# Re-timed hand-overs between the passes of a four-pass transformer kernel

## The edit

- `leave` and `wait_ended` drop GpSimd and SyncE; instead the other engines wait for the semaphore of the added residual tiles.
- Pass 1 loads tiles 4 and 5 of pass 2 in its last step and its GpSimd makes their parameters; their statistics go ahead of the last residual additions on VectorE.
- Pass 2 prepares tiles 4 to 7 of pass 3 in its last step, as every other step prepares four tiles. Pass 3 no longer prepares them.
- Pass 3 begins with 20 groups of projections instead of 24 and 4 transposes; V of tiles 2 and 3 goes into slots 4 and 5 of its first step.
- Six of the 12 weight conversions are issued in steps 2 to 7 of pass 1, the other six one a step in pass 3.
- At the start of the kernel VectorE, not ScalarE, evicts the transposes of tiles 0 to 3.
- In pass 2, `act_xn` of the second tile of a step moves from the middle of the k groups to behind them.

```diff
-        self.s_end = {e: new(f"end_{e}") for e in ("pe", "act", "dve", "pool", "sp")}
+        self.s_end = {e: new(f"end_{e}") for e in ("pe", "act", "dve")}
...
@@ Stream.wait_ended
-        for name in ("pe", "act", "dve", "pool", "sp"):
+        for name in ("pe", "act", "dve"):
             if name != me:
                 e.wait_ge(self.s_end[name], k)
+        if me != "pool":
+            e.wait_ge(self.s_ap, 8 * NSTRIPE * k)
...
@@ L0Attn.sp
             self.sp_x_again(e, n + 1)
+            if s == NSTRIPE - 1:
+                self.next.sp_x(e, 4)
+                self.next.sp_x(e, 5)
@@ L0Attn.pool
             if 1 <= s <= 6:
                 self.next.pool_weight(e, s - 1)
+            if s >= 2:
+                self.next.next.next.pool_convert(e, s - 2)
...
         self.pool_params_out(e, n - 1)
+        for t in (4, 5):
+            self.next.pool_params_in(e, t)
         self.pool_store(e, n - 2)
         self.pool_store(e, n - 1)
@@ L0Attn.dve
         for t in range(TPS):
             self.dve_stats_in(e, t)
+            if t >= 2:
+                self.dve_xT(e, t - 2, self.ring.bank(("x", t - 2)))
+        for t in (2, 3):
+            self.dve_xT(e, t, self.ring.bank(("x", t)))
@@ L0Ffn.order, pe, act, dve, pool, and the like in sp
-            n, more = 4 * s + 8, s + 2 <= NSTRIPE
+            n, more = 4 * s + 8, s + 2 <= NSTRIPE + 1
@@ L0Ffn.pool
-        for t in range(TPS):
-            self.pool_params_in(e, 4 + t)
+        for t in (6, 7):
+            self.pool_params_in(e, t)
@@ L0Ffn.act
-                if more and s >= 1 and co in (1, 4):
-                    self.act_xn(e, n + 8 + co // 4)
+                if more and s >= 1 and co == 1:
+                    self.act_xn(e, n + 8)
...
             if more and s >= 1:
+                self.act_xn(e, n + 9)
                 self.act_xn(e, n + 10)
@@ L0Ffn.dve
+        self.dve_stats_in(e, 4)
+        self.dve_stats_in(e, 5)
         self.prev.dve_final(e, last - 1)
         e.wait_ge(self.s_mu[1], 16)
         self.dve_mix_k(e, 0, 0, NCH)
         self.prev.dve_final(e, last)
         self.st.leave(e, "dve")
-        self.dve_stats_in(e, 4)
-        self.dve_stats_in(e, 5)
         self.dve_carry(e, 1)
@@ L1Attn.slot_dense, and the like in pe and act
         if j in (4, 5):
-            return [self.g_w(s - 1, j - 2, eh) for eh in range(2)] if s >= 1 else []
+            return [self.g_w(s - 1, j - 2, eh) if s >= 1 else
+                    self.g_v(0, j - 2, eh) for eh in range(2)]
@@ L1Attn.sp
-        for n in range(4, 8):
-            self.sp_x(e, n)
         for r in range(4):
             self.sp_swap(e, 0, r)
@@ L1Attn.pool
-        for n in range(4, 8):
-            self.pool_params_in(e, n)
         self.st.wait_ended(e, "pool", self.k)
...
             if s < 6:
-                for i in (2 * s, 2 * s + 1):
-                    self.next.pool_convert(e, i, self.s_cv)
+                self.next.pool_convert(e, 6 + s)
@@ L1Attn.act
             for co in range(4 * half, 4 * half + 4):
                 self.act_raw(e, 0, 2 * half, co, self.g_q(0, co))
-                if not half:
-                    self.act_xn(e, 4 + co)
-                elif co == 5:
-                    self.act_xT(e, 7, self.ring.bank(("x", 7)))
...
@@ L1Attn.dve
-        for n in range(4, 8):
-            self.dve_stats_in(e, n)
         e.wait_ge(self.prev.s_rmm, 8 * NSTRIPE)
@@ build_program
                 p.pool(e)
-                st.leave(e, "pool")
...
                 p.sp(e)
-                st.leave(e, "sp")
```

More of the change, by code:

```diff
@@ L230, in pe_xT, with dve_xT @@
         self.pe_tr(e, bank, st.xn[g % st.NXN]).then_inc(st.s_tp, 1)
+    def dve_xT(self, e, n, bank):
+        st, g = self.st, self.N0 + n
+        e.wait_ge(st.s_tp, g + 1)
+        e.tensor_copy(self.x_cols(n),
+                      bank.bitcast(BF16).rearrange("p (c w) -> p c w", c=NCH)
+                      ).then_inc(st.s_T, 1)
     def act_xT(self, e, n, bank):
@@ L674, in act @@
             self.act_xn(e, t)
-            self.act_x(e, t)
         for s in range(NSTRIPE):
@@ L844, in act_wait_xnT @@
             e.wait_ge(self.s_xk, 8 * (u - 1))
-            e.wait_ge(self.s_carry, u)
+            e.wait_ge(self.s_carry, min(u, NSTRIPE))
     def sp_mu(self, e):
@@ L851, in sp @@
     def sp(self, e):
-        for n in range(4, 10):
+        for n in range(6, 10):
             self.sp_x(e, n)
@@ L856, in sp @@
             self.sp_x_again(e, n)
-            if s + 2 <= NSTRIPE:
+            if s + 2 <= NSTRIPE + 1:
                 self.sp_x(e, n + 10)
@@ L860, in sp @@
             self.sp_x_again(e, n + 1)
-            if s + 3 <= NSTRIPE:
+            if s + 3 <= NSTRIPE + 1:
                 self.sp_x(e, n + 12)
@@ L879, in pool @@
     def pool(self, e):
-        for t in range(TPS):
-            self.pool_params_in(e, 4 + t)
+        for t in (6, 7):
+            self.pool_params_in(e, t)
         for s in range(NSTRIPE):
-            n, more = 4 * s, s + 2 <= NSTRIPE
+            n, more = 4 * s, s + 2 <= NSTRIPE + 1
             if more:
@@ L912, in pe_first_banks_read @@
     def pe_first_banks_read(self, e):
[L915 to L919, removed]
+        nb = len(self.pj)
+        for b in range(4):
+            e.wait_ge(*[w for i, w in enumerate(self.ring.read) if i % nb == b][-1])
     def pe_psum_read(self, e):
-        e.wait_ge(self.s_T, self.N0 + 4 * NSTRIPE + 4)
+        e.wait_ge(self.s_T, self.N0 + 4 * NSTRIPE + 8)
         e.wait_ge(self.s_out, 8 * NSTRIPE)
@@ L1161, in dve @@
         for s in range(NSTRIPE):
-            nxt, more, n = s + 1 < NSTRIPE, s + 2 <= NSTRIPE, 4 * s
+            nxt, more, n = s + 1 < NSTRIPE, s + 2 <= NSTRIPE + 1, 4 * s
             if more:
@@ L1227, in __init__ @@
         self.s_nrm = n("out_normed")
-        self.s_th, self.s_cv = n("tanh"), n("weights_converted")
+        self.s_th = n("tanh")
         self.s_otp, self.s_ofm = n("o_transposed"), n("ofm")
@@ L1234, in dense_start @@
     def dense_start(s):
-        return 0 if s < 0 else 24 if s == 0 else 52 + 32 * (s - 1)
+        return 0 if s < 0 else 20 + 32 * s
     def g_q(self, u, co):
@@ L1240, in g_q @@
             return co + (8 if co >= 4 else 0)
-        return self.dense_start(u - 1) + co + (0 if co < 4 else 8 if u >= 2 else 4)
+        return self.dense_start(u - 1) + co + (0 if co < 4 else 8)
     def g_k(self, u, co):
@@ L1248, in g_v @@
         if u == 0:
-            return 8 + k + (8 if t >= 2 else 0)
-        return self.dense_start(u - 1) + 16 + (4 if u >= 2 else 0) + k + (
-            4 if k >= 4 else 0)
+            return 8 + k + (self.dense_start(0) + 8 - 12 if t >= 2 else 0)
+        return self.dense_start(u - 1) + 20 + k + (4 if k >= 4 else 0)
     def g_batch(self, u, r):
@@ L1267, in g_w @@
             return self.dense_start(last) + 4 + k
-        return self.dense_start(s) + 20 + (4 if s >= 1 else 0) + k
+        return self.dense_start(s) + 24 + k
     def order(self):
-        for g in range(24):
+        for g in range(20):
             yield "d", g
-            if g in (7, 9, 11, 13):
-                yield "x", 4 + (g - 7) // 2
         for s in range(NSTRIPE):
@@ L1403, in pool @@
             if s == NSTRIPE - 1:
-                e.wait_ge(self.s_cv, 16 * 12)
+                e.wait_ge(self.next.s_cv, 16 * 12)
                 e.wait_ge(self.s_mm, self.g_v(s, 3, 1) + 1)
@@ L1568, in pe @@
                 self.pe_qk(e, 0, co, 0, self.g_q(0, co))
-                if half and co == 5:
-                    self.pe_x(e, 7)
             for co in range(4 * half, 4 * half + 4):
@@ L1573, in pe @@
             if not half:
[L1574 to L1577, removed]
-                if not half:
-                    self.pe_x(e, 5 + t)
+                for t in range(2):
+                    for eh in range(2):
+                        self.pe_v(e, 0, t, eh)
         for s in range(NSTRIPE):
@@ L1601, in pe @@
                             self.pe_qk(e, s + 1, co, D, self.g_k(s + 1, co))
-                elif 4 <= j < 6 and s >= 1:
+                elif 4 <= j < 6:
                     for eh in range(2):
-                        self.pe_w(e, s - 1, j - 2, eh)
+                        if s >= 1:
+                            self.pe_w(e, s - 1, j - 2, eh)
+                        else:
+                            self.pe_v(e, 0, j - 2, eh)
                 elif 6 <= j < 10 and nxt:
@@ L1704, in act @@
             if not half:
[L1705 to L1710, removed]
+                for t in range(2):
+                    for eh in range(2):
+                        self.act_v(e, 0, t, eh)
         self.st.wait_ended(e, "act", self.k)
@@ L1727, in act @@
                                      (self.g_k if j >= 2 else self.g_q)(s + 1, co))
-                elif 4 <= j < 6 and s >= 1:
+                elif 4 <= j < 6:
                     for eh in range(2):
-                        self.act_w(e, s - 1, j - 2, eh)
+                        if s >= 1:
```

(8 more changed lines are left out.)

## The program it belongs to

```python
x = x + _layernorm(_L0_attn_ref(_layernorm(x), ...))  # pass 1: (Q K^T * causal) V, no softmax
x = x + _layernorm(_L0_ffn_ref(_layernorm(x), ...))   # pass 2: r * (relu(k)^2 W_v), tokens mixed with the one before
x = x + _layernorm(_L1_attn_ref(_layernorm(x), ...))  # pass 3: rotary, softmax in blocks of 256
x = x + _layernorm(_L1_ffn_ref(_layernorm(x), ...))   # pass 4: silu(gate) * up, hidden 3072, weights int32 / 127

# pass 2, inner
x_prev = jnp.concatenate([jnp.zeros((B, 1, C), x.dtype), x[:, :-1, :]], axis=1)
xr = mu_r * x + (1.0 - mu_r) * x_prev
xk = mu_k * x + (1.0 - mu_k) * x_prev
r = jax.nn.sigmoid(jnp.einsum('btc,dc->btd', xr, W_r))
k_act = jnp.square(jax.nn.relu(jnp.einsum('btc,dc->btd', xk, W_k)))
out = r * jnp.einsum('btc,dc->btd', k_act, W_v)
```

## Baseline

| | before |
|---|---|
| time, median of 3 runs | 2715.6 us (2714.49 to 2716.21) |
| profiled execution, its own time | 2712.76 us |
| its span, slowest core (core 2) | 2711.2 us |
| TensorE busy | 2556.8 us (94%) |
| VectorE, ScalarE, GpSimd busy | 1308.2, 1142.3, 616.7 us |
| share of the chain that ended last: TensorE, DMA, GpSimd, issue | 71%, 9%, 6%, 5% |
| granted TensorE clock, mean of the core | 0.981 |

### Profiler output for the unedited kernel

How to read it: one execution, slowest core, us unless ns; L and a number is a source line. 1 busy time by engine, 2 the same in 40 slices (tenths; PEclk the granted TensorE clock), 3 DMA queues, 4 the chain that set the end, 5 groups by cost and what they waited for, 6 DMA issues and landing times.

```text
span 2711.2 us, 47867 instructions; the slowest of 8 cores (2684.5 to 2711.2 us)
## 1 busy us (share of the span) xinstructions
PE 2556.8 (94%) x16352; PEld 1267.4 (47%) x16352; DVE 1308.2 (48%) x2241; ACT 1142.3 (42%) x1859; POOL 616.7 (23%) x1017
## 2 busy tenths in 40 slices
PE   6999999978999978999999998899999999999998
PEld 3555555533444434555555555344444444444443
DVE  1555555566666625667766775432323232323222
ACT  4444444434555535777776775212121212112110
POOL 2222222213556541122312222310101010100000
PEclk9999999988999999999999999999999999999999
DMA  9433333423554434766677635530101011211101
GB/s 191 106 109 109 108 112 108 122 74 115 164 156 140 148 129 114 129 134 141 141 141 159 133 94 179 195 124 32 63 32 70 24 71 39 78 43 52 47 16 47
DMA packets 99290, 283.80 MB, mean 105 GB/s; under 512 B 9904, under 2 KB 40848, under 8 KB 98864
## 3 DMA queue, kind: packets, MB, share of 16 engines
q0 software_dynamic: 55040, 129.51, 20.6%
q1 hardware_dynamic: 44016, 151.23, 17.9%
HBM read 239.29 MB, written 85.98 MB: 120 GB/s over the span
## 4 chain that ended last, share of the span: by engine, by line
PE 71%; DMA 9%; POOL 6%; issue 5%; DVE 4%; DVEq 3%; ACT 2%; SPq 1%; POOLq 0%; ACTq 0%
PE p_pg L2038 23%; PE p_pd L2076 12%; PE p_pj L482 7%; PE p_pj L1458 4%; PE p_pj L503 4%; PE p_pj L584 4%; DMA c_xl<-xmid 3%; POOL c_xt L318 3%; PE p_pj L1469 3%; PE p_pj L1482 2%; DMA xmid<-c_xt 2%; PE p_pj L223 2%; DMA p_wv<-l0a_wvT 2%; PE p_pj L963 2%; DMA p_swp<-p_raw 1%
## 5 line engine op out<-in xcount | busy, mean ns | idle before, releaser
L2038 PE MATMUL p_pg<-p_xnT,p_wg 128*128 128x512 bf16 x1440 | 341.8, 380 | 9.8 <-ACT p_sl L1998 8.6
L2038 PE MATMUL p_pg<-p_xnT,p_wu 128*128 128x512 bf16 x1440 | 341.0, 380 | 0.0
L2076 PE MATMUL p_pd<-p_wd,p_hact 128*128 128x512 bf16 x1536 | 336.2, 379 | 0.0
L2015 DVE TENSOR_TENSOR p_hact<-p_pg,p_sl 128x512 bf16<-128x512 f32 x180 | 124.4, 691 | 432.1 <-PE p_pg L2038 418.0
L1998 ACT ACTIVATE p_sl<-p_pg 128x512 f32<-128x512 f32 x180 | 107.3, 597 | 492.6 <-PE p_pg L2038 489.7
L186 POOL TENSOR_SCALAR c_ve<-c_mvo 128x1 f32<-128x1 f32 x128 | 53.2, 416 | 1071.8 <-DVE c_mvo L261 1071.1
L175 DVE BATCH_NORM_STATS2 c_sti<-c_xl 128x6 f32<-128x512 f32 x252 | 161.2, 681 | 214.5 <-DMA c_xl<-xmid 108.4
L1458 PE MATMUL p_pj<-p_xnT,p_wqkv 128*128 128x512 bf16 x1024 | 237.8, 387 | 16.2 <-ACT p_raw L1642 15.6
L2076 PEld LDWEIGHTS p_pd<-p_wd,p_hact 128*128 128x128 bf16 x1536 | 149.1, 98 | 174.6
L2038 PEld LDWEIGHTS p_pg<-p_xnT,p_wg 128*128 128x128 bf16 x1440 | 141.1, 98 | 181.1 <-issue 12.4
L186 POOL TENSOR_SCALAR c_ve<-c_mvi 128x1 f32<-128x1 f32 x128 | 51.5, 402 | 756.3 <-DVE c_mvi L180 744.3
(11 more groups left out here) (127 smaller groups left out, 4048.4 us busy)
## 6 DMA issues: line engine op xcount, KB each, us to landing
xmid<-c_xt POOLq DMA_DIRECT2D x96, 512.0 KB, 3.9
c_xl<-xmid SPq DMA_DIRECT2D x96, 512.0 KB, 5.2
c_xt<-xmid SPq DMA_DIRECT2D x96, 512.0 KB, 3.8
c_xt<-x_in SPq DMA_DIRECT2D x34, 512.0 KB, 4.4
p_swp<-p_raw SPq DMA_DIRECT2D x128, 128.0 KB, 3.3
y<-c_xt POOLq DMA_DIRECT2D x32, 512.0 KB, 3.0
c_xl<-x_in SPq DMA_DIRECT2D x30, 512.0 KB, 6.7
p_wqkv<-l1a_wqkvT POOLq DMA_DIRECT2D x6, 1024.0 KB, 11.6
```

The lines of the kernel that those rows point to most:

```text
L2015: e.tensor_tensor(self.hact[hc], self.pg[(2 * hc + 1) % 4], self.silu[hc % 2], ALU.mult).then_inc(self.s_ha, 1)
L2038: ins = e.matmul(bank, w[hc // 6][:, o:o + 128], self.xnT[:, c * 512:(c + 1) * 512], start=(c == 0), stop=(c == NCH - 1))
L2076: ins = e.matmul(self.pd[g % 3], self.hact[hc][:, t * 128:t * 128 + 128], self.wd[hc // 6][:, (hc % 6) * D + eh * 512: (hc % 6) * D + eh * ...
```

## A guess before measuring

TensorE was taken to set the time at both hand-overs, standing still there behind late tiles. 6 + 19 + 2 = 27 us off 2715.6 us gave 2688.5 us, range 2672 to 2704.

## On the chip

The kernel now needs 1.2% less time.

The changed kernel takes 2684.33 us (median of 5 runs, lowest 2680.43) against 2716.16 us for the kernel before on the same chip; the ratio is 0.988, 95% interval 0.9853 to 0.9907. On a second chip it took 2684.73 against 2729.85, ratio 0.986 (0.9814 to 0.9907). Medians are over all executions; ratios leave out executions in which one half of the chip ran disturbed.

A forecast was written before the change was run, and what follows sets the result against it.

The forecast's parts named there:

- the second term: From pass 2 to pass 3: three TensorE waits go (15.2 us), plus 1.7 and 2 us; 19 us off.
- the third: Drains removed ahead of pass 4 and one weight piece converted a step in pass 3: may give 2 us.
- hand-over 1-2: From pass 1 to 2: the 7.85 us wait goes, 3 us taken back for statistics, 1 us for half-clock matmuls; 6 us off.
- the 19 us at hand-over 2-3: From pass 2 to 3: waits of 11.09, 2.55 and 1.55 us go, 1.7 us of slow matmuls, 2 us for V.
- only move: Pass 2 to 3: the four transposes of tiles prepared in pass 2 change place only; no term in the sum.
- the 3.11 us that TensorE had idle there: Around pass 3's slots without projections: idle time to take in four V groups, of which 2 us counted as gain.
- The 1.7 us for matmuls at half clock: Pass 2 to 3: matmuls at 0.43 us each behind the longest wait run faster once it goes; about 1.7 us.
- The 2 us for conversions and drains: Pass 3 and ahead of pass 4: one conversion a step instead of two and no drains may give 2 us.
- The DMA engines have room in pass 1: Pass 1: its DMA engines can take the conversions moved there; no loss counted.
- The forecast's way to the slower side: Pass 1: conversions queue ahead of GpSimd's stores, later reloads wait, six steps lose 6 us each; about 2725 us; slower 0.03.
- The start of the kernel: First tiles of the kernel: no gain, since the weights' loads fill that stretch.

## Review

### Why the prediction was right in total, and where it was not

The forecast was 27 us less, made of 6 us at the hand-over from pass 1 to 2, 19 us at the hand-over from pass 2 to 3, and 2 us for the removed drains and the spread conversions together. The kernel went from 2716.2 to 2684.3 us, 32 us less. That the total came so close is luck: the second term was over by 10 us, the third under by about as much.

**The measured gain has two causes, and the forecast had counted on one of them.** One is the shorter hand-overs: 6.0 us less on the median core from pass 1 to 2, 8.6 from pass 2 to 3 and 4.8 from pass 3 to 4. The other is that pass 3 issues one weight conversion a step instead of two: 15.2 us less there, of which 6.8 us were lost again in pass 1, which now issues the others. On one chip, where the kernel before took 2731.6 us, the hand-over changes alone (conversions left two a step in pass 3) gave 2706.8 us, ratio 0.992 (0.986 to 0.998), and the spread conversions alone (all else as before) 2705.2 us, ratio 0.990 (0.983 to 0.997). Both together took 2684.7 us on a chip where the kernel before took 2729.9. Within their intervals the two parts are equal.

**The hand-over 1-2 came out at its size: 6 us forecast, 82.4 to 76.4 us measured** from the start of pass 2 to its second step. The forecast took the 7.85 us wait for the normalised tile 4 out and gave 3 us back for the two tiles of statistics that now run ahead of the k mix. The wait went, and with it 2.13 us ahead of another transpose. The statistics cost less than 3 us: TensorE's waits for the mix went from 0.9 to 2.0 us, 1.18 of them at its first matmul. What filled the sum was not in it: a later transpose waits 5.34 instead of 3.66 us.

**The step that failed is the 19 us at hand-over 2-3; it gave 8.6** (177.0 to 168.4 us from the last step of pass 2 to the second of pass 3). The sum had taken the three waits of the projections (11.09, 2.55 and 1.55 us, ScalarE evicting late) out and assumed that nothing else would end last in their place. They went, and the first scores came 26.5 us sooner after the first projection, 9 of them because V groups and transposes stand elsewhere now. Around them three things were mis-sized:

- The four transposes of tiles 4 to 7 were said to "only move". The last step of pass 2, from its first k projection to pass 3's first projection, grew from 38.7 to 46.9 us, 8.2 us and not the 2.4 us of four transposes at 0.61 us. Adding four entries to a ring of eight PSUM banks turned it by half, and pass 3's first projection landed on banks that pass 2 used last: 4.64 us of waiting for a VectorE output, where it had been 0.58. With pass 3's banks laid in the other half, the stage was 3 us shorter.
- Four groups of V, the value projections, moved into two slots without projections (a slot is a sixteenth of a step of pass 3), and of the 3.11 us that TensorE had idle there 2 us were counted as room. But the moved groups had covered a chain of other engines: eviction, swap DMA, rotation, maximum. Without them TensorE waited 7.38 us behind the first scores. With V put back ahead of the scores that wait was 0.55 us and the stage 2.5 us shorter, so this part of the change costs time.
- The 1.7 us for matmuls at half clock did not vanish with the waits. The half clock moved behind the new ones (granted clock 0.83 in the 20 us from the first scores on, in every core), and with V put back it came 20 us later.

**The 2 us for conversions and drains was mis-sized most.** Pass 3 from its second to its last step went from 480.7 to 465.5 us, and to 464.2 with the conversions alone changed. With two conversions a step the swaps of the rotation landed late, and VectorE and TensorE waited behind them; with one a step TensorE's waits there were a few us in all, and with none pass 3 was no shorter (465.5). From pass 3's last step to pass 4's first down projection 4.8 us went (151.1 to 146.3); the stage takes 147.0 with the hand-over part alone and 152.2 with the conversions alone. That the missing drains did it is argued, not isolated: TensorE's longest wait there went from 8.6 to 4.5 us. In the changed kernel this stretch's waits read:

```profile
PE p_po L1554 <- DVE p_otm L1809: 5.6, 3, 2.7
PE p_pg L2042 <- ACT p_sl L2002: 4.5, 1, 4.5
```

**"The DMA engines have room in pass 1" was wrong, by 7 us.** Pass 1 grew from 339.8 to 346.6 us over the steps with conversions. The forecast's way to the slower side was that residual stores wait behind the conversions and six steps lose 6 us each. Residual stores did land later (14.0 us in step 2 instead of 8.4), but none of TensorE's waits in these steps is for them. What happened is that TensorE itself stops, two or three times in these steps, for 1 to 3.2 us: idle time in which it waited for nothing that the profile shows, and none of it in a kernel without conversions in pass 1. On the median core these stops add up to 4.8 us and all its idle time grew by 5.6 (2.8 to 8.4); the rest of the 6.8 us is in matmuls that took longer. That they are waits for the engine's own next instructions is shown in the last section.

**A cost that the forecast did not name is 3.2 us in the middle of pass 2** (286.8 to 290.0 us for steps 1 to 7; 287.0 with the conversions alone, 289.6 with the hand-over part alone). The change moved the normalisation of the second tile of a step behind the k groups. TensorE's waits in steps 2 to 5 of pass 2, changed kernel:

```profile
PE p_pj L226 <- ACT c_xn L212: 14.3, 7, 2.8
PE p_pj L953 <- ACT p_xnT L247: 0.8, 1, 0.8
```

In the kernel before, the transposes waited 2.1 us in that window and V waited 8.3 us for the activation of k. So the new order of ScalarE seems to have traded one wait for a longer one. It was not run by itself.

**The start of the kernel was right at nothing.** With VectorE evicting, the first projection starts 3.8 us sooner (21.5 instead of 25.3 us), and the second step begins at 97.8 instead of 97.4: weights arrive no sooner, and TensorE now waits 6.4 us for W_v where it had waited 4.1.

What stays open: with the hand-overs changed and two conversions a step, pass 3 took 497.2 us, 16 more than in the kernel before with the same two a step. One reason may be the chip: the two traces are from different ones, and the kernel before itself was 15 us slower on the one of the 497.2 us (2731.6 against 2716.2 us), while kernels with one conversion a step took 463 to 467 us in pass 3 on all three chips. Another is that the cores entered pass 3 closer together in that run (first scores within 3.6 us above the median core, 11.1 before), so that their conversions meet. A trace of the kernel before on that chip would tell; there is none.

### What to carry to other kernels

- When a wait is taken out, ask what stood in its shadow: here a DMA swap with the rotation behind it, and a PSUM ring whose phase turned when four entries were added. Count the new last link before counting the gain.
- Work that covers a chain of other engines is not free to move into an "empty" slot later on.
- Background DMA has a dose, and it differs by pass. One 1.5 MB conversion a step was free in the softmax pass, and two cost 15 us or more; in the pass with many small matmuls one already cost 7 us and two 24. The count of bytes moved does not tell this; run the doses 0, 1 and 2.
- A right total does not show that its terms are right. Here only the stage times did, with one part of the change run at a time.

### What the runs showed of the hardware that was not expected

TensorE stops for want of instructions when background DMA delays their refill. The stops are the idle stretches of over 1 us between steps 2 and 7 of pass 1 in which TensorE waits for nothing that the profile shows. Three readings of the traces say what they are.

- They come with DMA packets of 16 KB in the profile's queue 8, which it calls an instruction queue. Over all eight cores the changed kernel has 20 such stops and the one with all conversions in pass 1 has 56. Each has the start of a packet from 1.6 us before to 1.7 us after its beginning, with about 25 packets in the whole 350 us (for example a stop at 216.1 us for 3.45 us, with a packet from 216.8 to 218.4 us). As many packets run in the kernel without conversions in pass 1, where no stop over 1 us is found.
- They stand at fixed places of TensorE's own instruction stream. Count its records in order (matmuls, weight loads and the sequencer's own, 35685 in a core whose trace is complete, beside 139 of these packets, so one for 257 records) and take the number at a stop modulo 256. In the six cores with complete traces it is 188 at all 15 stops of the changed kernel, and 187 to 189 at all 41 of the other. So each stop is at the border of a block of 256 instructions.
- The packet comes too late there. With no conversions in pass 1 at least 81 records were left up to the next border when a packet started (median 199 of 256). With one conversion a step the fewest were 1; with two they were 1 as well, and the median fell to 129. (This counts one packet to a block.)

The stops fall in stretches where a matmul is issued every 20 to 70 ns, against 216 ns for the projections; there a block of 256 is used up fastest.

The Trainium skill, DMA: Bandwidth & Descriptors, section Queues, rings and completion order, says that each DMA engine goes round-robin between its queue rows a packet at a time and that one row serves the runtime's refills. By that rule a refill waits for packets of other rows. The length of the stops agrees: over all eight cores the longest was 4.6 us with two conversions a step and 3.2 us with one in the changed kernel, and with none there was no stop over 1 us. The row does not agree: the refill row of the Trainium skill is 14, and the packets at the stops are in queue 8.

Conversions also hold up what GpSimd issues behind them: in step 2 of pass 1 a 512 KB store landed after 14.0 us (median of two) with one conversion a step and after 39.0 us with two. DMA issues of that stretch with all conversions in pass 1:

```profile
wg<-l1f_wgT POOLq DMA_DIRECT2D x2, 1536.0 KB, 32.8
...
xmid<-c_xt POOLq DMA_DIRECT2D x1, 512.0 KB, 39.0
```
